# Splitting the second layer's expert weights during the first feed-forward, filling the slots after the weight loads, and scattering four units later

### What does this kernel compute?

```python
x = x + _L0_xattn_ref(_layernorm(x), ctx, ctx, Wq, bq, Wk, bk, Wv, bv, Wo, bo)   # 16 heads of 8
x = x + _L0_ffn_ref(_layernorm(x), ...)       # E = 8, top 2, hidden 512, gelu, and a shared expert
x = x + _L1_xattn_ref(_layernorm(x), ctx, Wq, Wk, Wv, Wo, bo)                    # 16 heads of 64
x = x + _L1_ffn_ref(_layernorm(x), ...)       # E = 8, top 2, hidden 352

def _L1_ffn_ref(x, Wg, W1, W2, W3):
    scores = xt @ Wg.T
    topk_scores, topk_idx = jax.lax.top_k(scores, 2)
    gate = silu(einsum('td,ehd->teh', xt, W1)); up = einsum('td,ehd->teh', xt, W2)
    y = einsum('teh,edh->ted', gate * up, W3)
    w = einsum('tke,tk->te', one_hot(topk_idx, E), topk_scores)
    return einsum('te,ted->td', w, y)
```

### What was edited?

Three edits. The split of layer 1's weights (32 pieces on GpSimd, each 128 x 544 elements) leaves attention 1; a load, a split of four pieces and two stores of each expert are now done in the dense feed-forward, with the buffers `xt` and `ct`, which nothing uses there. The slot fill is issued behind the first two weight loads of layer 0, the second of which waits for the first expert's split. The scatters of a group are issued in units 1 to 4 of the next group, and those of group 2 (the last whose rows the early part of the sparse stage takes) all behind the last unit.

```diff
@@ route_at
-    if u <= 1:
-        return [(g - 1, ("dispatch", 2 + u))] if g > 1 else []
-    steps = {11: ["logits"], 12: [0, 1, 2, 3, 4], 13: [8, "ranks"], 14: ["places", ("dispatch", 0)],
-             15: ["plan", ("dispatch", 1)] if g == NG - 1 else [("dispatch", 1)]}
+    if 1 <= u <= BPG:
+        return [(g - 1, ("dispatch", u - 1))] if g > 1 else []
+    steps = {11: ["logits"], 12: [0, 1, 2, 3, 4], 13: [8, "ranks"], 14: ["places"], 15: ["plan"] if g == NG - 1 else []}
@@ att_pool
-                if l and 8 <= n < 8 + 4 * E:
-                    e, piece = divmod(n - 8, 4)
-                    sparse_split(p, layers[l][1], e, piece // 2, piece % 2)
@@ ffn_sync, in the body of each expert s, and ahead of and behind the loop
                     load_gates(sp, X, s, i)
+                    keep_next(sp, X, s - 2)
+                    load_next(sp, X, s - 1)
...
+            sp.wait_ge(xt_ready, SPLIT_NO[1, NG - 1] + 1)
+            sp.wait_ge(bank7.filled, bank7.upto(("logits", 0)))
+            load_next(sp, X, 0)
...
+            keep_next(sp, X, E - 1)
+
+        def load_next(sp, X, e):
+            sp.dma_start(xt[:, 0:WCOLS1], a["w_1"][span(e * 128, 128), :]).then_inc(X.next_in, 16)
+
+        def keep_next(sp, X, e):
+            sp.wait_ge(X.next_split, 2 * e + 2)
+            rows = span(e * 128, 128)
+            sp.dma_start(w_split[rows, 0:WCOLS1 + WCOLS1 // 2], ct[:, 0:WCOLS1 + WCOLS1 // 2]).then_inc(X.kept[0], 16)
+            sp.dma_start(w_split[rows, WCOLS1 + WCOLS1 // 2:], xt[:, WCOLS1:WCOLS1 + WCOLS1 // 2]).then_inc(X.kept[1], 16)
+
+        def split_next(p, X, e):
+            p.wait_ge(X.next_in, 16 * e + 16)
+            for i in range(2):
+                until(p, X.kept[i], 16 * e)
+            for chunk in range(2):
+                c = slice(chunk * WCOLS1 // 2, (chunk + 1) * WCOLS1 // 2)
+                low = (ct, xt)[chunk][:, WCOLS1:WCOLS1 + WCOLS1 // 2]
+                p.tensor_tensor(ct[:, c].bitcast(F32R), xt[:, c], zeros[:, 0:WCOLS1 // 2], ALU.add
+                                ).then_inc(X.next_rounded, 1)
+                p.wait_ge(X.next_rounded, 2 * e + chunk + 1)
+                p.tensor_tensor(low.bitcast(F32R), xt[:, c], ct[:, c], ALU.subtract).then_inc(X.next_split, 1)
@@ ffn_pool
             route_power(p)
+            split_next(p, X, 0)
...
                             split_weights(p, X, 2 * pair + i, i, chunk, low)
+                    split_next(p, X, 2 * pair + i - 1)
@@ ffn_scalar, ahead of the copy that writes xt again
+            act.wait_ge(X.next_split, 2 * E)
+            for i in range(2):
+                act.wait_ge(X.kept[i], 16 * E)
             norm_copy(act, 2, 0)
@@ sparse_sync
-            load_weights(sp, X, 0)
-            for e in range(E):
-                sp.wait_ge(X.raw_split, 2 * e + 2)
-                sp.dma_start(w_split[e * 128:(e + 1) * 128, :], w_both[e % 2][:, :].bitcast(F32)).then_inc(X.kept[e % 2], 16)
-                if e + 1 < E:
-                    load_weights(sp, X, e + 1)
@@ sparse_pool
-            for piece in (2, 3):
+            for piece in range(BPG):
                 dispatch_pool(p, NG - 1, piece)
@@ the sync engine's block
+            load_weights(sp, X0, 0)
+            load_weights(sp, X0, 1)
+            for i in range(2):
+                sp.dma_start(b1[i][:, :], a["b1"][i * 128:(i + 1) * 128]).then_inc(X0.bias_in[i], 16)
             sp.wait_ge(blanked, 1)
             sp.dma_start(slots.rearrange(...), blank...).then_inc(cleared_slots, 16)
-            load_weights(sp, X0, 0)
-            load_weights(sp, X0, 1)
-            for i in range(2):
-                sp.dma_start(b1[i][:, :], a["b1"][i * 128:(i + 1) * 128]).then_inc(X0.bias_in[i], 16)
             sp.wait_ge(X0.h_ps, X0.early + 1)
             ffn_sync(sp, X0)
-            sp.wait_ge(X0.raw_split, 2 * E0)
             sparse_sync(sp, X1)
```

More of the change, by code:

```diff
@@ L1129, in __init__ @@
                 self.aw_raw = {w: b_("aw_raw_" + w, [128, INNER1]) for w in "vqk"}
+                self.next_in, self.next_rounded, self.next_split = s("next_in"), s("next_rounded"), s("next_split")
+                self.kept = [s("kept_a"), s("kept_b")]
                 self.bias_in = [s("bias_in_a"), s("bias_in_b")]
@@ L1430, in __init__ @@
                 self.rows = [y[:, i * RPP * ROW:(i + 1) * RPP * ROW] for i in range(ROWBUFS)]
-                self.w_in, self.rounded, self.raw_split = s("w_in"), s("rounded"), s("raw_split")
-                self.kept = [s("kept_a"), s("kept_b")]
                 self.w_got = [s(f"w_got{i}") for i in range(WBUFS)]
@@ L1448, in w @@
                 return self.weights(i)[0:rows, at + cols.start:at + cols.stop]
[L1450 to L1461, removed]
-        def sparse_sync(sp, X):
-            load_weights(sp, X, 0)
-            for e in range(E):
-                sp.wait_ge(X.raw_split, 2 * e + 2)
-                sp.dma_start(w_split[e * 128:(e + 1) * 128, :], w_both[e % 2][:, :].bitcast(F32)).then_inc(X.kept[e % 2], 16)
-                if e + 1 < E:
-                    load_weights(sp, X, e + 1)
+        def sparse_sync(sp, X):
             def fetch_weights(i):
@@ L1485, in sparse_sync @@
             for i in range(2):
-                sp.wait_ge(X.kept[i], 16 * (E // 2))
+                sp.wait_ge(X0.kept[i], 16 * E)
             sp.wait_ge(planned, 1)
```

### Where does the old version spend its time?

How to read it: one execution, slowest core, us unless ns; L and a number is a source line. 1 busy time by engine, 2 the same in 40 slices (tenths; PEclk the granted TensorE clock), 3 DMA queues, 4 the chain that set the end, 5 groups by cost and what they waited for, 6 DMA issues and landing times.

```text
span 870.2 us, 15594 instructions
## 1 busy us (share of the span) xinstructions
PE 721.0 (83%) x4446; PEld 539.3 (62%) x4446; DVE 586.9 (67%) x1430; ACT 536.7 (62%) x1707; POOL 381.8 (44%) x356
## 2 busy tenths in 40 slices
PE   4663798878799999999998999797998977769980
PEld 2231444545577778777686777664876857759880
DVE  4741879696768877777887775764586574737664
ACT  1660566565566798888786875553576561437760
POOL 4733757573312222222501565656645243254451
PEclk9985989999999999999999999988999997879995
DMA  7995000000114111111100033222210005589944
GB/s 182 148 147 81 2 25 1 1 1 1 49 50 138 73 43 43 72 72 72 74 1 2 1 123 112 78 78 99 81 53 26 2 4 176 186 297 313 340 158 145
DMA packets 42267, 77.20 MB, mean 89 GB/s; under 512 B 5548, under 2 KB 32432, under 8 KB 37328
## 3 DMA queue, kind: packets, MB, share of 16 engines
q1 hardware_dynamic: 39696, 72.06, 29.3%
q0 software_dynamic: 2496, 4.24, 1.4%
HBM read 53.37 MB, written 23.82 MB: 89 GB/s over the span
## 4 chain that ended last, share of the span: by engine, by line
PE 52%; DVE 19%; issue 12%; DMA 6%; POOL 5%; ACT 3%; SPq 0%; DVEq 0%; POOLq 0%; ACTq 0%
PE bank L679 8%; PE bank L681 7%; PE bank L680 7%; PE bank L750 5%; PE bank L771 4%; PE bank L785 3%; DMA y<-slots 3%; PE bank L1283 3%; PE bank L1284 3%; PE bank L1285 3%; PE bank L811 3%; DVE xn L323 2%; DVE hl__x L1346 2%; POOL p L953 2%; DVE negmax L985 2%
## 5 line engine op out<-in xcount | busy, mean ns | idle before, releaser
L883 ACT ACTIVATE p<-bank,negmax 128x128 f32<-128x128 f32 x512 | 181.0, 374 | 75.5 <-DVE negmax L985 74.8
L953 POOL TENSOR_TENSOR p<-p,rtotal 128x512 f32<-128x512 f32 x128 | 134.8, 1059 | 71.9 <-DVE rtotal L992 71.7
L985 DVE TENSOR_REDUCE negmax<-bank 128x4 f32<-128x512 f32 x128 | 87.8, 687 | 110.3 <-PE bank L771 60.6
L1346 DVE TENSOR_TENSOR hl__x<-h__x,hh__x 128x512 fp32r<-128x512 f32 x144 | 116.4, 824 | 37.7 <-ACT hh__x L1335 36.1
L1333 ACT ACTIVATE h__x<-bank,b 128x512 f32<-128x512 f32 x144 | 99.1, 688 | 44.7 <-PE bank L681 24.4
L785 PEld LDWEIGHTS bank<-ident,p 128*128 128x128 f32 x512 | 64.2, 146 | 96.0 <-POOL p L953 61.1
L785 PE MATMUL bank<-ident,p 128*128 128x128 f32 x512 | 81.7, 284 | 46.5 <-POOL p L953 45.0
L883 ACT ACTIVATION_READ_ACCUMULATOR p<-bank,negmax 128x1 f32 x512 | 109.4, 214 | 0.0
L1335 ACT ACTIVATE hh__x<-bank,b 128x512 fp32r<-128x512 f32 x144 | 98.0, 681 | 0.0
L701 ACT ACTIVATE k_hi<-bank 128x512 fp32r<-128x512 f32 x64 | 38.2, 599 | 85.0 <-PE bank L681 83.7
L1207 POOL TENSOR_TENSOR w_both<-w_raw,zeros 128x512 fp32r<-128x512 f32 x18 | 26.3, 1463 | 141.1 <-PE bank L1285 100.0
(11 more groups left out here) (195 smaller groups left out, 1786.7 us busy)
## 6 DMA issues: line engine op xcount, KB each, us to landing
halves<-w_split SPq DMA_DIRECT2D x13, 1088.0 KB, 7.2
w_both<-w_split SPq DMA_DIRECT2D x10, 1088.0 KB
w_split<-w_both SPq DMA_DIRECT2D x8, 1088.0 KB, 5.0
slots<-blank SPq DMA_DIRECT2D x1, 8450.0 KB, 64.4
gate__x<-gate_rows SPq DMA_DIRECT2D x7, 1024.0 KB, 4.8
w_raw<-in_w SPq DMA_DIRECT2D x9, 512.0 KB, 4.1
w_raw<-in_w SPq DMA_DIRECT2D x8, 544.0 KB, 5.9
y<-slots SPq DMA_DIRECT2D x23, 130.0 KB, 5.3
```

The source lines that it names most:

```text
L883: ins = act.activation(A.p[n % SLOTS][:, j * 128:(j + 1) * 128], bank[n % 2][:, j * 128:(j + 1) * 128], ACT.Exp, bias=negmax[:, col:col + ...
L953: p.tensor_tensor(pr, pr, rtotal[:, s:s + 4].rearrange("p (h o) -> p h o", o=1).to_broadcast([128, 4, 128]), ALU.mult).then_inc(A.normed, 1)
L985: v.tensor_reduce(negmax[:, s:s + 4], bank[n % 2][:, :].rearrange("p (h s) -> p h s", h=4), AX_X, ALU.max, negate=True).then_inc(A.maxed, 1)
L1346: v.tensor_tensor(X.h_lo[r][:, :], X.h[r][:, :], X.h_hi[r][:, :].bitcast(F32), ALU.subtract).then_inc(X.lo_done, 1)
```

### What were the times without the change?

| what | value |
|---|---|
| median of three launches | 868.16 us |
| the profiled execution, its time / its span | 871.96 us / 870.2 us |
| busy: PE, DVE, ACT, POOL | 721.0, 586.9, 536.7, 381.8 us |
| slot fill (slots<-blank), 8450 KB, issue to landing | 64.4 us |
| split of one half chunk (L1207), mean of one | 1463 ns |
| the difference of layer 0's hidden, DVE (L1346), x144, mean of one | 824 ns |
| stretch 53 to 78 us: PE busy, PEclk | 5.06 of 25.00 us, 0.64 |
| stretch 250 to 500 us (dense feed-forward): PE busy, PEclk | 238.10 of 250.00 us, 0.99 |
| stretch 570 to 620 us (attention 1): PE busy, PEclk | 41.64 of 50.00 us, 0.86 |
| stretch 620 to 655 us (attention 1): PE busy, PEclk | 34.09 of 35.00 us, 1.00 |

### Faster or slower?

The kernel now needs 3.4% less time.

The changed kernel took 836.34 us (median; 835.81 to 839.07), beside 866.63 us for the kernel before, the median of four launches. The ratio is 0.966, with a 95% interval of 0.960 to 0.972. The profiled launch has a span of 834.9 us, beside 870.2.

The account below looks back on a forecast made before the run. The prediction took TensorE to bound the kernel nearly everywhere, with GpSimd's in-order normalisation holding it back in places. Its terms summed as 868.2 - 23 - 1 - 13 + 2 = 833 us, between 824 and 846.

Parts of the forecast that it names:

- The fill: Before attention 0: GpSimd's 24.8 us wait for the first weights goes; 21 us gained, 2 us more for the clock.
- Attention 1: Between the normalisations: TensorE's 17.3 us of waits for them shrink; 13 us gained, plus 1 us at the last group.
- TensorE's waits on the normalisations: Attention 1, ahead of the last group: of 12.8 us of TensorE's waits, 10 us would be gained.
- The term for the clock: Attention 1: 3 us gained, as the granted clock was 0.86 with the waits and 1.00 without.
- the next limit: Attention 1: VectorE's row maxima and scalings take some of the 12.8 us back, so 10 are counted.
- The step on the last group: End of attention 1: removing TensorE's 4.5 us at the wait for `place` moves the sparse stage's start by about 1 us.
- The cost in the dense feed-forward: Dense feed-forward: 32 added GpSimd pieces of about 1.35 us, with loads and stores, cost 2 us.
- the strongest way to the other side: Dense feed-forward: pieces delay VectorE's hidden difference, TensorE pays 43 us against 37 saved: 874 us; slower had chance 0.02.

### Why the time was forecast rightly, by two terms that were wrong

**The main cause.** The change made the kernel 3.4% faster (866.63 to 836.34 us) for two reasons, the slot fill behind the weight loads and the scatters moved away from the wait for `place`. With these two parts alone, the splits left where they were, the kernel took 837.05 us, 0.967 of the kernel before (0.963 to 0.971), where the whole change has 0.966 (0.960 to 0.972). Moving the fill alone took 16.5 us off (865.47 to 849.43), and moving the scatters too another 12.4. The third part, the move of the splits, adds nothing that can be measured to these two: it saved 13.4 us of attention 1 (247.7 to 234.3) and cost 12.7 us of the dense feed-forward (237.3 to 250.0). Without the move of the scatters it was worth 3.5 us (849.43 to 845.98).

**The fill: the mechanism right, the size perhaps too large.** The prediction said that GpSimd's wait of 24.8 us for the first weights behind the 8450 KB fill would go, that the fill would then be hidden, and that it is worth 23 us. Between the traces attention 0 ended 22.4 us earlier. With the fill's move alone it ended 24.2 us earlier and no other stage moved by over 1 us; the timed launches give 16.5 us for it (12.5 to 20.5). The fill hardly costs anything where it now runs: the first split starts 25.3 us earlier (52.81 instead of 78.08 us), so about 1 us is lost behind it. The mechanism is shown; the exact size is not, as the traced launch of before (871.96 us) was one of its slower ones, and by the timed launches 23 us may be too much.

**Attention 1: the mechanism right, the size wrong.** The prediction counted 10 us for TensorE's waits on the normalisations, 3 for the clock and 1 for the last group, 14 in all; the stage gained 24.3. The term for the clock was mis-sized most. For the same number of matmuls TensorE was busy for 231.9 us at a granted clock of 0.94 before, and for 221.7 us at 0.98 after, which is 10.2 us where 3 were charged. The prediction had read the clock of one stretch of 50 us, not of the stage, and charged less than even that stretch gives: 41.64 us busy at 0.86 would be some 5.8 us shorter at the full clock (an estimate from that row). TensorE's idle time went from 26.7 to 12.6 us, 14.1 us where 11 were charged. The reserve of 2.8 us held back for "the next limit", VectorE, wasn't needed: in the part of the stage ahead of the last `place`, where 12.8 us of waits for the normalisations went, the idle time shrank by 13.7 us. The step on the last group was right: the way from its `place` to the first rows was 16.5 us and is 16.1, though TensorE's wait of 4.5 us in it is gone.

**What carried it.** The prediction left open how splits and scatters share the gain. With the fill moved in all four cases, attention 1 took 259.4 us with neither moved, 247.7 with the scatters moved, 241.8 with the splits moved and 234.3 with both. The scatters held things up because GpSimd, in order, stopped at the wait for `place` for up to 10.9 us with normalisations behind it. Of the splits it was mainly their work and not the wait for their weights: with the fill and the scatters moved and the pieces cut from 544 to 8 or 64 elements a partition, all loads and waits kept, attention 1 was 235.1 us long instead of 247.7, though GpSimd still waited 26.1 us for the weights. That work held TensorE up through the normalisations, as the prediction had it (waits of 4.7 us with full pieces, 1.2 with tiny ones), and about as much in a way that it did not name, through the routing steps that VectorE does beside the pieces (6.7 and 3.4 us). (Tiny pieces also let the next load be asked for earlier: GpSimd's wait for the weights fell from 33.4 to 26.1 us, so a part of the difference may lie there.)

**The cost in the dense feed-forward: wrong.** The prediction charged 2 us, beside the remark that GpSimd was busy there for only 73 of 250 us. (It also reckoned with one expert of added pieces in some 38 us; the trace has one in about 25.) The stage grew by 12.6 us, from 237.4 to 250.0. That an engine is idle says nothing of what its work does to the engine beside it. The added pieces, 32 with a mean of 1.59 to 1.69 us by kind, slow VectorE's instructions that read two operands from SBUF: the difference of the hidden went from a mean of 824 ns to 1013, and the sum of the outputs from 771 to 904, while the multiplication that takes its input from PSUM stayed at 0.74 us. The stretch beside a run of added pieces shows it in VectorE's timeline of the changed kernel:

```profile
365.02 0.69 DVE L1378 TENSOR_TENSOR hl__x<-h__x,hh__x 128x512 fp32r<-128x512 f32 x1 [0.70 <-ACT hh__x L1364]
365.63 0.75 DVE L1400 SCALAR_TENSOR_TENSOR weighted_x<-bank,b,gate__x 128x512 f32<-128x512 f32 x1
366.41 1.23 DVE L1403 TENSOR_TENSOR y<-y,weighted_x 128x512 f32<-128x512 f32 x1
367.57 5.98 DVE L1378 TENSOR_TENSOR hl__x<-h__x,hh__x 128x512 fp32r<-128x512 f32 x4
```

and in GpSimd's:

```profile
365.73 1.37 POOL L1222 TENSOR_TENSOR ct<-xt,zeros 128x544 fp32r<-128x544 f32 x1 [8.54 <-DMA xt<-in_w]
367.17 1.69 POOL L1225 TENSOR_TENSOR ct<-xt,ct 128x544 fp32r<-128x544 f32 x1
368.82 1.81 POOL L1222 TENSOR_TENSOR ct<-xt,zeros 128x544 fp32r<-128x544 f32 x1
370.71 1.68 POOL L1225 TENSOR_TENSOR xt<-xt,ct 128x544 fp32r<-128x544 f32 x1
```

Four differences take 5.98 us beside the pieces, and 0.69 us each without them. TensorE's product with the hidden waits for that chain, ScalarE's activation included: it had 15.7 us of idle time before it where it was 8.7. With each added piece cut from 544 to 8 elements a partition, and the same loads and stores, the stage was 237.2 us long, the difference at 836 ns, and the kernel at 824.44 us. So the whole cost is the pieces' work, and none that shows is the DMA traffic, although that rose from 63 to 111 GB/s in the stage. The Trainium skill, "SBUF — State Buffer", section "SBUF: two separate sides", states that VectorE and GpSimd share one pair of SBUF ports as a lock that is held for a whole instruction, against VectorE's operations with two SBUF inputs among others; the trace agrees (the difference takes 0.69 us alone and up to 1.86 us beside a piece, and 0.74 us unchanged for the one with a PSUM input). The prediction did name this as the strongest way to the other side, with TensorE paying all 43 us of the pieces; it paid 12.6 of them.

**Why the sum held all the same.** The forecast 833 us lay 3 us from the measured median, because 10 us too little for attention 1's gain and 11 us too little for the feed-forward's cost offset each other. That is luck, and no proof of the terms. Between the medians the change took off 30.3 us where the sum had 35.

### What carries over to other kernels?

Before work is moved to a stage in which its engine is idle, look at what the engines on the chain of that stage share with it: here GpSimd's pieces moved from a stage where they used up GpSimd's own lead and slowed VectorE's routing (13.4 us together) to one where they slowed VectorE on TensorE's chain (12.7 us), and next to nothing was won. Ahead of a wait in an in-order stream, put everything that doesn't need it, as with the scatters (11.7 us of attention 1 for a change of places). And take the value of a stall from TensorE's idle time and from its busy time at the granted clock over the whole stage: in attention 1 the busy time was 10.2 of the 24.3 us gained.

### What did the runs show of the hardware?

GpSimd's pieces in attention 1 take a mean of 1.35 or 1.38 us by kind and leave VectorE's longest instructions as they are, which all read PSUM (the difference of the keys took a mean of 680 ns in a stretch with the pieces and 678 ns without). The same kind of piece in the dense feed-forward takes 1.59 to 1.69 us and slows VectorE's operations with two SBUF operands. So the cost of such a piece lies with what VectorE is doing beside it, and it goes both ways. In attention 1 too the operations that touch SBUF alone pay: with full pieces and with tiny ones the cast of the normalised input (128 x 512, three of them) had a mean of 1038 and 718 ns, and the routing's count (128 x 8, nine of them) 461 and 254 ns.

The granted clock, the mix of the two levels of 1.2 and 2.4 GHz as a share of the higher, was 0.64 in the 25 us in which TensorE was busy for 5.06 us, and 1.00 in the same stretch with the fill moved, where it was busy for 21.93 us.
